# L2 and L3 cross-attention with 64-row score products and a mix whose values are stationary

## What was changed

The scores become four products in place of two: each takes 64 rows (four heads) of the queries as weights and streams 256 columns of keys; two such products use different halves of the rows of the array. The mask and position products of L3 now come first. In the mix the values are the weights, 32 columns wide, in four column groups, and the transposed probabilities (128 columns) stream; a second set of such products has a block of ones as weights, so the denominators come out as wide as the mix, 128 x 256. The mix leaves TensorE already transposed, so the two transposes and the copy behind them are gone. The reciprocal is taken over 256 elements a row, and the multiply writes `oT`. In L3 (`sink`) ScalarE first copies the denominators and adds 1. The preparation of keys and values is laid out anew.

```diff
@@ -2131,19 +2132,18 @@
     dve = e.chain["dve"]
     with ExitStack() as ctx:
         sb = memory(e, ctx, name)
-        HALF_XH = XH // 2
+        HALF_XH, QUARTER = XH // 2, XH // 4
         wq, wk, wv, wo, own_head = given.wq, given.wk, given.wv, given.wo, given.own_head
         keysT = sb("keysT", [P, DCH, BATCH, CTX])
-        keys = sb("keys", [P, DCH, BATCH, HALF_XH, CTX])
+        own_quarter = sb("own_quarter", [P, QUARTER])
+        keys = sb("keys", [P, DCH, BATCH, QUARTER, CTX])
         qT = sb("qT", [P, BATCH, DCH, P])
-        V1 = sb("V1", [P, BATCH, HALF_XH, 2, XD + 1])
-        MIX = XH * (XD + 1)
+        V1 = sb("V1", [P, BATCH, HALF_XH, 2, XD])
+        V1_ones = sb("V1_ones", [P, 2, XD])
         probs = sb("probs", [P, BATCH, XH, CTX])
         probsT = sb("probsT", [P, BATCH, HALF_XH, P])
         top = sb("top", [P, BATCH, XH])
-        den = sb("den", [P, BATCH, XH])
-        rec = sb("rec", [P, BATCH, XH])
-        o = sb("o", [P, BATCH, D])
+        den = sb("den", [P, BATCH, D])
         oT = sb("oT", [P, BATCH, DCH, P])
         if biased:
             bq, bk, bv, bo = given.bq, given.bk, given.bv, given.bo
@@ -2226,12 +2226,14 @@
                     dve.link(v.tensor_copy(pos_f[:, 0:CTX], key_pos[:]))
                     dve.link(v.tensor_scalar(pos_f[:, 0:CTX], pos_f[:, 0:CTX], slopes[:, 0:1], None, ALU.mult))
                     in_parts(key_parts, pos_f[:, 0:CTX], rest[:, 0:CTX])
-                dve.link(v.memset(V1[:], 0.0))
+                v.memset(V1[:], 0.0)
+                dve.link(v.memset(V1_ones[:], 0.0))
                 for half in range(2):
-                    ones = v.memset(V1[half * CTX:(half + 1) * CTX, :, :, half, XD:], 1.0)
+                    ones = v.memset(V1_ones[half * CTX:(half + 1) * CTX, half, :], 1.0)
                 ones.then_inc(s.prep_ready.sem, 1)
                 v.wait_ge(s.prep_ready.sem, s.prep_ready.at(0))
                 v.wait_ge(given.loaded, given.all)
+                v.tensor_tensor(own_quarter[:], own_head[:, 0:QUARTER], own_head[:, QUARTER:], ALU.add)
                 if not biased:
                     v.tensor_scalar(mask[:], mask_i[:], 0.0, MASKED, ALU.is_equal, ALU.mult)
                 v.wait_ge(s.prep_psum.sem, s.prep_psum.at(0, 1))
@@ -2243,25 +2245,27 @@
                     dve.link(v.tensor_copy(kt, kp))
                 for half in range(2):
                     for b in range(BATCH):
-                        v.tensor_tensor(keys[:, half, b, :, :], keysT[:, half, b, :].unsqueeze(1).broadcast_to((P, HALF_XH, CTX)),
-                                        own_head[:].unsqueeze(2).broadcast_to((P, HALF_XH, CTX)), ALU.mult)
+                        v.tensor_tensor(keys[:, half, b, :, :], keysT[:, half, b, :].unsqueeze(1).broadcast_to((P, QUARTER, CTX)),
+                                        own_quarter[:].unsqueeze(2).broadcast_to((P, QUARTER, CTX)), ALU.mult)
                 v.wait_ge(s.prep_psum.sem, s.prep_psum.at(0, 2))
                 for b in range(BATCH):
-                    for half in range(2):
-                        r = slice(half * CTX, (half + 1) * CTX)
-                        of = ps[4][r, b * D:(b + 1) * D].rearrange("p (h two x) -> p h two x", two=2, x=XD)[:, :, half, :]
-                        to = V1[r, b, :, half, 0:XD]
-                        if biased:
-                            v.tensor_tensor(to, of, bv[r, :].rearrange("p (h two x) -> p h two x", two=2, x=XD)[:, :, half, :], ALU.add)
-                        else:
-                            v.tensor_copy(to, of)
+                    for two in range(2):
+                        r = slice(two * CTX, (two + 1) * CTX)
+                        in_heads = lambda ap: ap.rearrange("p (half g a two x) -> p half g a two x", half=2, g=2, a=2, two=2)[:, :, :, :, two, :]
+                        of = in_heads(ps[4][r, b * D:(b + 1) * D])
+                        to = V1[r, b, :, two, :].rearrange("p (g half a) x -> p half g a x", g=2, half=2)
+                        for half in range(2):
+                            if biased:
+                                v.tensor_tensor(to[:, half], of[:, half], in_heads(bv[r, :])[:, half], ALU.add)
+                            else:
+                                v.tensor_copy(to[:, half], of[:, half])
         end(1, s.prep_psum, s.prep_ready)
         if not biased:
             end(1, s.ones_set)
 
         two = (s.c_ready, s.cT_psum, s.cT_ready, s.scores_psum, s.max_ready, s.probs_ready, s.probsT_psum, s.probsT_ready,
-               s.mix_psum, s.mix_ready, s.mixT_psum, s.mixT_ready, s.out_psum, s.ln_var, s.ln_rstd,
-               s.q_psum, s.q_ready) + ((s.bias_added,) if biased else ())
+               s.mix_psum, s.mix_ready, s.out_psum, s.ln_var, s.ln_rstd,
+               s.q_psum, s.q_ready) + ((s.bias_added,) if biased else ()) + ((s.den_ready,) if sink else ())
         begin(2, *two)
 
         BANKS = 4
@@ -2286,15 +2290,19 @@
                 def scores(m):
                     pe.wait_ge(s.q_ready.sem, s.q_ready.at(m.it, m.k))
                     pe.wait_ge(s.probsT_ready.sem, s.probsT_ready.before(m.it, m.k))
-                    for half in range(2):
-                        bank = ps[BANKS * m.b + 2 + half]
-                        mm = pe.matmul(bank, qT[:, m.b, half, :], keys[:, half, m.b, :, :].rearrange("p h n -> p (h n)"), start=True, stop=biased)
+                    for g in range(2):
+                        bank = ps[BANKS * m.b + 2 + g]
                         if not biased:
                             tile = bass.ds(m.it + m.b * TILES, 1)
-                            pe.matmul(bank, e.ident_bf[:], mask[:, tile, :].broadcast_to((P, HALF_XH, CTX)), start=False, stop=False)
-                            mm = pe.matmul(bank, flat(query_rows[:, tile, :]),
-                                           key_rows[:, m.b, half * HALF_XH:(half + 1) * HALF_XH, :].rearrange("p h n -> p (h n)"),
-                                           start=False, stop=True)
+                            pe.matmul(bank, e.ident_bf[:], mask[:, tile, :].broadcast_to((P, HALF_XH, CTX)), start=True, stop=True)
+                            pe.matmul(bank, flat(query_rows[:, tile, :]),
+                                      key_rows[:, m.b, :, :].rearrange("p (half g a) n -> p half g (a n)", half=2, g=2)[:, :, g, :],
+                                      start=False, stop=True, skip_group_check=True)
+                    for half in range(2):
+                        for g in range(2):
+                            own = slice(g * P // 2, (g + 1) * P // 2)
+                            mm = pe.matmul(ps[BANKS * m.b + 2 + g][:, half * D:(half + 1) * D], qT[own, m.b, half, :], flat(keys[own, half, m.b, :, :]),
+                                           start=biased and half == 0, stop=True, skip_group_check=True)
                     mm.then_inc(s.scores_psum.sem, 1)
 
                 def probs_transposed(m):
@@ -2307,20 +2315,20 @@
                 def mix(m):
                     pe.wait_ge(s.probsT_ready.sem, s.probsT_ready.at(m.it, m.k))
                     pe.wait_ge(s.ln_var.sem, s.ln_var.before(m.it, m.k))
-                    for j in range(XH // 2):
-                        mm = pe.matmul(ps[BANKS * m.b + 1][:, j * 2 * (XD + 1):(j + 1) * 2 * (XD + 1)], probsT[:, m.b, j, :], flat(V1[:, m.b, j, :, :]),
-                                       start=j == 0, stop=True, skip_group_check=True)
+                    for half in range(2):
+                        for at, of in ((0, V1[:, m.b]), (D, None)):
+                            for g in range(2):
+                                for a in range(2):
+                                    j = 4 * g + 2 * half + a
+                                    to = slice((2 * g + a) * 2 * XD, (2 * g + a + 1) * 2 * XD)
+                                    mm = pe.matmul(ps[BANKS * m.b + 1][to, at + half * P:at + (half + 1) * P],
+                                                   flat(V1_ones[:]) if of is None else flat(of[:, j, :, :]), probsT[:, m.b, j, :],
+                                                   start=(half, at) == (0, 0), stop=True, skip_group_check=True)
                     mm.then_inc(s.mix_psum.sem, 1)
 
-                def mix_transposed(m):
+                def projected(m):
                     pe.wait_ge(s.mix_ready.sem, s.mix_ready.at(m.it, m.k))
-                    for ch in range(DCH):
-                        mm = pe.transpose(ps[BANKS * m.b + 1][:, ch * P:(ch + 1) * P], o[:, m.b, ch * P:(ch + 1) * P], e.ident[:])
-                    mm.then_inc(s.mixT_psum.sem, 1)
-
-                def projected(m):
-                    pe.wait_ge(s.mixT_ready.sem, s.mixT_ready.at(m.it, m.k))
-                    bank = ps[BANKS * m.b + 1][:, D:2 * D]
+                    bank = ps[BANKS * m.b + 1][:, 0:D]
                     for ch in range(DCH):
                         mm = pe.matmul(bank, oT[:, m.b, ch, :], wo[:, ch, :], start=ch == 0, stop=ch == DCH - 1)
```

(30 more changed lines are left out.)

## What the kernel has to compute

```
Q = (query @ W_q.T).reshape(b, q_len, 16, 16).transpose(0, 2, 1, 3)   # L2 adds b_q, b_k, b_v, b_o
K, V = likewise from the context, k_len = 64
scores = einsum('bhqd,bhkd->bhqk', Q, K) / 4                          # L3: + bias, masked to -inf
e = exp(scores - max(scores))
attn = e / sum(e)                                                     # L2
attn = e / (1.0 + sum(e))                                             # L3
out = einsum('bhqk,bhkd->bhqd', attn, V).transpose(0, 2, 1, 3).reshape(b, q_len, 256) @ W_o.T
x = x + out
```

## The kernel as it stood

| what | value |
|---|---|
| time, median of 3 runs | 2137.06 us (2134.89 to 2137.64) |
| the profiled execution: its own time, its span | 2136.02 us, 2134.2 us |
| busy over the span | PE 76%, DVE 52%, ACT 35%, POOL 22% |
| L2 stage, 1397 to 1480 us of the span | PE busy 82.96 of 83.00 us, DVE 58.79, ACT 40.73 |
| L3 stage, 1745 to 1805 us of the span | PE busy 60.00 of 60.00 us, DVE 35.69, ACT 21.61 |
| granted clock, 1386 to 1488 us and 1725 to 1830 us | 0.97 and 0.96 |
| one tile, from one scores product to the next | L2 6.58 us, L3 7.99 us (from 1776.26 to 1784.25 us) |

### Profiler output for the unedited kernel

The page is one execution under the profiler, slowest core; times in us unless marked ns, Lnnn a source line. Parts: engine busy times, 40 slices in busy tenths (PEclk is TensorE's granted clock), DMA queues, the critical chain, the costliest instruction groups (busy, mean ns, idle before and its releaser), DMA issues. The chain is left out here.

```text
span 2134.2 us, 31972 instructions
## 1 busy us (share of the span) xinstructions
PE 1632.4 (76%) x9560; PEld 1214.3 (57%) x9561; DVE 1113.2 (52%) x2565; ACT 757.4 (35%) x1808; POOL 470.1 (22%) x483
## 2 busy tenths in 40 slices
PE   5965999999999999999978288199253599526990
PEld 4752666666666666666656277178241376425990
DVE  3335666666666666666646400567766665531212
ACT  1212454445555545455532022044162133102330
POOL 1012222222112222222211310612314100051005
PEclk9977999999999999999985599599575699557995
DMA  5001000000000000000020211430100000121114
GB/s 201 0 0 46 1 1 0 0 0 0 1 21 27 1 0 0 0 0 0 1 95 23 79 47 42 125 147 0 30 0 0 3 0 0 35 71 50 37 34 123
DMA packets 30065, 66.49 MB, mean 31 GB/s; under 512 B 6438, under 2 KB 21815, under 8 KB 28460
## 3 DMA queue, kind: packets, MB, share of 16 engines
q1 hardware_dynamic: 23900, 48.99, 6.4%
q0 software_dynamic: 6096, 16.65, 2.9%
HBM read 51.04 MB, written 14.59 MB: 31 GB/s over the span
## 5 line engine op out<-in xcount | busy, mean ns | idle before, releaser
L1062 PE MATMUL banks<-l_ffn_h2T,l_ffn_w 128*128 128x128 f32 (+1 forms) x1536 | 184.0, 278 | 32.2 <-ACT l_ffn_h2T L1175 32.2
L1062 PEld LDWEIGHTS banks<-l_ffn_h2T,l_ffn_w 128*128 128x128 f32 (+1 forms) x1536 | 172.7, 181 | 42.7 <-issue 38.9
L987 PE MATMUL banks<-l_ffn_in_wqkv,l_ffn_hT 128*128 128x512 f32 x384 | 192.2, 611 | 1.9 <-issue 1.1
L1155 ACT ACTIVATE l_ffn_work<-banks,l_ffn_att_bias,l_ffn_att_scale 128x256 f32<-128x256 f32 x256 | 140.5, 568 | 52.2 <-DVE l_ffn_att_bias L1296 52.2
L1009 PE MATMUL banks<-l_ffn_kT,l_ffn_qT 128*128 128x512 f32 x256 | 133.0, 602 | 0.0
L258 POOL TENSOR_TENSOR rstd<-mean_var,neg_half 128x1 f32 (+1 forms) x80 | 46.0, 576 | 348.7 <-DVE mean_var L251 348.6
L1295 DVE TENSOR_REDUCE l_ffn_att_top<-banks 128x2 f32<-128x512 f32 x128 | 88.5, 692 | 62.6 <-PE banks L1009 62.6
L2048 POOL DMA_INDIRECT l_experts_rows<-l_experts_y_rows,l_experts_back x64 | 62.3, 974 | 262.3 <-DMA l_experts_y_rows<-l_experts_y 243.4
L1185 ACT ACTIVATE l_ffn_gate<-banks,l_ffn_layer_cols 128x128 f32<-128x128 f32 x192 | 59.7, 362 | 135.5 <-PE banks L1062 135.5
L2008 DVE COPY l_route_c_all<-l_ffn_in_w 128x1024 f32 x39 | 27.2, 697 | 148.7 <-PE banks L1941 96.6
L1071 PE MATMUL banks<-l_ffn_in_w,l_ffn_ff 128*128 128x256 f32 (+1 forms) x384 | 99.6, 388 | 0.0
(11 more groups left out here) (378 smaller groups left out, 3717.4 us busy)
## 6 DMA issues: line engine op xcount, KB each, us to landing
l_ffn_in_w<-in_L_w SPq DMA_DIRECT2D x2, 4096.0 KB, 20.7
l_experts_y_rows<-l_experts_y SPq DMA_DIRECT2D x63, 128.0 KB, 1.7
l_ffn_in_down<-in_L_down SPq DMA_DIRECT2D x1, 4096.0 KB, 13.6
l_experts_c_rows<-l_route_c_all SPq DMA_DIRECT2D x2, 2048.0 KB, 8.3
l_ffn_in_wqkv<-in_L_wqkv SPq DMA_DIRECT2D x1, 3072.0 KB, 13.0
l_ffn_w<-in_L_w SPq DMA_DIRECT2D x2, 1364.0 KB, 7.0
x_res<-in_x SPq DMA_DIRECT2D x4, 512.0 KB, 5.3
l_ffn_rot<-in_rotary SPq DMA_DIRECT2D x2, 1024.0 KB, 4.8
```

What stands on the lines that cost most here:

```text
L987: mm = pe.matmul(ps[:, m.bank + 1 + n, :], hT[:, m.b, m.odd, ch, 1 - ch:P + 1 - ch], wqkv[:, bass.ds(m.layer, 1), ch, n * INNER:(n + 1) * ...
L1062: mm = pe.matmul(ps[0:FW[j], m.bank + j // 2, to:to + P], w1[:, ch, at:at + FW[j]], h2T[:, ch, m.b, :], start=(j % 2, n, ch) == (0, 0, 0), ...
L1155: ex = nc.scalar.activation(work[:, m.b, slot, :], ps[:, m.bank + slot // 2, (slot % 2) * 2 * P:(slot % 2 + 1) * 2 * P], ACT.Exp, bias=bia ...
```

## On the chip

The kernel needs nearly the same time, 0.34% more.

The changed kernel takes 2145.01 us (median of 10 runs, 2135.93 to 2146.75), against 2136.38 us for the kernel before (11 runs, 2134.18 to 2137.64). The medians lie 8.6 us apart. The ratio over the runs is 1.0034, with a 95% interval of 1.0023 to 1.0046, so the changed kernel is slower, by 0.2 to 0.5%. The forecast was 2168 us, 31 us slower.

What follows compares the result with a forecast made beforehand. The prediction took a loop through VectorE's wider reciprocal, the normalise and TensorE's transposes and mix to bound both stages. L2 tiles add 20 us, L3 tiles 7 and the clock 5 to about 2136 us: 2168 us, range 2130 to 2200.

Steps and rivals of the forecast that it cites:

- The direction: Whole kernel: slower than before, forecast 2168 us, with chances slower 0.86, the same 0.04, faster 0.10.
- the tiles of the two stages: L2 and L3 loops: each L2 tile 1.27 us longer, 20 us over 16 tiles; L3 tiles longer, 7 us over 16.
- The reciprocal: VectorE, in front of the next tile's normalise: 256 elements a row instead of 16, 1.9 us, 1.65 more.
- The mix: TensorE: 32 passes at the pace of the two-column-group mix in the attention before, 1.9 us against 1.71.
- the way to the other side: Four column groups fully side by side: mix 0.9 us, tiles 6.85 and 7.4, about 2131 us; faster had chance 0.10.
- The sum of an L2 tile: L2 loop from reciprocal through normalise, TensorE's L299 and mix back to the reciprocal: 7.85 us, 1.27 more than before.
- The L3 tile: L3 loop with ScalarE's denominator copy before the reciprocal: 8.4 us against 7.99, 7 us over 16 tiles.
- The clock: TensorE idle about a quarter of each tile, so its granted clock, 0.97, may fall a little: some 5 us more.

## Afterwards

### Why the prediction was right in direction and wrong in size

**The main cause of the measured outcome.** The reciprocal went from 16 to 256 elements a row, 0.26 to 1.76 us, and it stands on VectorE in front of the normalise that TensorE's next transposes wait for. That ate what the change took from TensorE: with a copy in the reciprocal's place the kernel took 2095.8 us, 49 us less than the changed kernel's 2145.0; with only the normalise put ahead of the reciprocal, 2126.0 us, nearly all of it gained in L3. By the tiles alone this made an even result, L2 tiles 0.4 us longer and L3 tiles 0.3 us shorter. The last 8 or so microseconds, which make the difference from the kernel before, come with falls of TensorE's clock to 1.2 GHz inside the two loops. They added about 1.6 us to each of six tiles, 9.7 us, in the one execution traced. With the 64-row scores taken back, which gives TensorE more work, the steady tiles had no fall and the kernel took 2136.7 us, the time of before (ratio 1.0004, interval 0.9994 to 1.0013). With every scores product run twice the six falls were gone too, and the kernel took 2140.5 us (ratio 1.0021, interval 1.0012 to 1.0031, which overlaps that of the changed kernel).

**The direction, in part luck.** The prediction added 27 us for the tiles of the two stages and 5 us for the clock. Measured, the two loops without the falls were 2.1 us shorter than before, and the mix's 0.9 us on 32 tiles, 28 us, is about the whole of that difference. The sign of the result came from the falls, and not from the longer tiles that the prediction gave as the reason.

**The reciprocal, right.** The prediction had 1.9 us for 256 elements, from 203 ns for 8 and 0.26 us for 16, and a loop from the reciprocal through multiply, normalise, transposes and the rest of TensorE's step back to the mix. The reciprocal took 1.76 us, and the trace shows that loop: TensorE idle 1.87 us with the normalise as releaser. The Trainium skill ("VectorE: DVE Perf Modes", "First, the fixed hardware budget") says that a reciprocal is an iterative divide with a repeat count of 8, and not one simple step for each element. The trace agrees in kind: (1757 - 258) / 240 = 6.2 ns an element against 1.2 ns for the subtraction (1225 ns for 1024).

**The mix, wrong, and the step that failed.** The prediction took 1.9 us for the mix against 1.71 before, on the argument that a product's two passes must follow each other on their group, so that only neighbours overlap, as two column groups do in the first attention. It took 1.01 us. Four groups ran fully side by side. The narrow slice of the timeline of the changed kernel from 1450.985 to 1451.01 us has four passes starting in it:

```profile
1450.99 0.32 PE L2324 MATMUL banks<-L__probsT,L__V 128*32 128x128 f32 x4
```

and the whole mix is 8 passes every 0.22 us. The pace of the two-group mix (60 ns a pass) was the pace of two groups, not a limit of passes; four groups gave 0.89 us of it back on every tile. The prediction named this case as the way to the other side, and for the length of the tiles it was the right one: 6.85 and 7.4 us were named, 6.95 to 7.05 and 7.71 were measured. It also named a time of 2131 us, which did not come: L3 tiles were 0.3 us longer than named, and the falls added 9.7 us. The Trainium skill ("TensorE: Matmul & The Clock Gate", "Part 3: Packing small matmuls — row/col tiling") has products on different tiles of the array running at the same time; the trace agrees, and it also shows it for float32 with its two passes. When the products of one group stood next to each other the mix took 2.39 us, so the gain hangs on the order as well.

**The sum of an L2 tile.** Predicted: reciprocal 1.9, multiply, normalise and signal 1.0, transposes to the mix 2.85, mix 1.9, signal 0.2, together 7.85. Measured: from the reciprocal's start to the next tile's transposes 2.80, from there to the mix 3.00, mix 1.01, signal 0.14, together 6.95. All but the mix is within 0.2 us.

**The L3 tile, wrong by the same term.** Predicted 8.4 us, measured 7.71: the copy of the denominators on ScalarE and its signals were sized nearly right (0.89 us from the product behind the mix, at 1766.95, to the reciprocal, at 1767.84; 0.75 predicted), and the mix was 0.9 too long. It turned a forecast loss of 0.41 us a tile, 7 us in all, into a gain of 0.28 us a tile.

**The clock, right in kind and too small.** The prediction allowed 5 us for a lower granted clock in TensorE's waiting. The falls cost about 9.7 us in the profiled execution, and without them the change would have ended near no difference. They came where TensorE rested no longer than 1.9 us at a time in L2 and 1.3 in L3. The spread of the changed kernel's runs, from 2135.9 to 2146.8 us, fits falls that come in some executions and not in others: the mean granted clock was 0.864 in the fastest of them and about 0.859 in those near 2145 us. The Trainium skill ("TensorE: Matmul & The Clock Gate", "Part 1: The HAM clock gate (the "warmup" mystery)") says that TensorE's clock is throttled by default and that activity releases it. The added work agrees with that: with it, no falls at 60.33 of 70 and 82.86 of 85 us busy, where the changed kernel had six falls at 52.12 and 72.56. But with the scores changed alone the clock fell three times in L3 at 83.52 of 85 us busy. With the mix's products group after group TensorE had more to do than in the changed kernel, and the clock fell three times in L2 and never in the loop of L3. And the changed kernel itself had one fall in L2, where TensorE rested more, and five in L3. So busy time in the records doesn't tell alone when it falls. What does stays open, and so does why less work in the scores brought the falls of L3.

### What to carry to other kernels

Before a product is laid out so that a denominator comes out as wide as the result, price the reciprocal by its elements: here it cost 1.50 us of VectorE a tile, against 0.70 us that the mix saved on TensorE. Then look at what stands behind it in that engine's order: moving one independent instruction ahead of it was worth 19 us, nearly all in L3, while in L2 VectorE's own work then set a tile just as long. When work is taken from a TensorE that was always busy, look at its granted clock in the trace, tile by tile: here the stage that got lighter got slower. And when products go to different column groups, put neighbours on different groups: here four groups took 1.01 us for 32 passes where two groups, in the first attention, took about 1.9.

### What the runs showed of the hardware

- Float32 passes with 128 x 32 weights on four column groups start four at a time, 8 of them every 0.22 us; with the groups one after another some run alone at 0.11 us each and the others in twos, 2.39 us for the 32 in place of 1.01.
- Four scores products of 64 rows and 256 columns, two on each half of the rows, take 0.97 us to the next work of TensorE (from 1394.04 to 1395.01 us with the scores run twice) where two of 128 rows and 512 columns took 1.80.
- The VectorE reciprocal takes 148 to 258 ns for 1 to 16 elements a row and 1757 ns for 256 out of PSUM, nearly the same as out of SBUF (1753 ns).
- The granted clock can fall to 1.2 GHz in the middle of a steady loop and come back, at 1.6 us for each fall. With 1 us a tile of throw-away products the traced execution had none of the six falls in its loops, and the median was 4.5 us lower, with overlapping intervals. A high busy share did not rule falls out: three came at 83.52 of 85 us busy.
